# A message-passing layer on one core: its opening in another order, and a one-hot compared out of PSUM instead of SBUF

### Which function is being tuned?

```python
h = jnp.maximum(_layernorm(x, axis=-1), 0.0)
agg = segment_sum(edge_weight[:, None] * h[dst], src, 6250)
agg_e = segment_sum(edge_weight[:, None] * edge_attr, src, 6250)
out = x + concatenate([agg, agg_e], axis=1) @ W + b
```

### What does the change do?

The roots of the variances are taken per part of x, so that `normalize` of one part can run on VectorE between the statistics of later parts; before, one root over all 49 columns followed the last part's statistics. The ends of the index ranges are reduced after part 0 instead of part 1; the two copies that make `src_by_chunk` go from VectorE to GpSimd. The first loads of edges are issued ahead of the stores of g; the table clearings are issued from ScalarE's queue instead of SyncE's. VectorE's first `make_X` no longer waits for all stores of g, and its first `make_S` waits for two of the four. In the loop `make_D` reads its compared column from the PSUM bank `TC_ps` and no longer from the copy in SBUF; a new semaphore `D_set` says that it is done, and TensorE's writes to that bank (`back`, `count_before`) wait for it instead of `T_set`. The product of edge attributes and weights (`weigh_attributes`) moves out of `make_X` to a place behind `add_O`.

```diff
@@ -396,27 +403,32 @@
                 at = sp.value_load(base_i[0:1, bass.ds(m, 1)], min_val=0, max_val=N)
                 sp.dma_start(G_r[0:WIN_R, s, :], g_dram[bass.ds(at, WIN_R), :]).then_inc(rwindow_in[s], 16)
 
+            load_redges(0, 0)
+            load_edges(0, 0)
+            sp.wait_ge(by_chunk_set, 1)
+            sp.dma_start(src_dram.rearrange("(g c) -> g c", c=2 * GROUP), src_by_chunk.rearrange("g r c -> g (r c)")).then_inc(by_chunk_out, 16)
             sp.wait_ge(ends_set, 2)
             for a in range(2):
                 sp.dma_start(ends_dram[a, 0:P].unsqueeze(1), ends[:, a, 0:1]).then_inc(ends_out, 16)
                 sp.dma_start(ends_dram[a, P:P + NG].rearrange("(p r) -> p r", r=2), ends[0:HALF_NG, a, 1:3]).then_inc(ends_out, 16)
-            load_redges(0, 0)
             sp.wait_ge(zeros_set, 1)
-            clear_table(0)
-            sp.wait_ge(by_chunk_set, 1)
-            sp.dma_start(src_dram.rearrange("(g c) -> g c", c=2 * GROUP), src_by_chunk.rearrange("g r c -> g (r c)")).then_inc(by_chunk_out, 16)
+            sp.dma_start(g_dram[NP:NP + P, :], zeros[:, 0:F]).then_inc(g_out, 16)
             sp.wait_ge(ends_out, 64)
             sp.dma_start(ends_bc[:].rearrange("p a g -> p (a g)"), ends_dram.rearrange("a g -> (a g)").partition_broadcast(P)).then_inc(ends_in, 16)
-            clear_table(1)
-            sp.dma_start(g_dram[NP:NP + P, :], zeros[:, 0:F]).then_inc(g_out, 16)
+            load_edge_weights()
+            load_edges(1, 1)
+            sp.wait_ge(by_chunk_out, 16)
+            load_sources(0, 0)
+            load_sources(1, 1)
+            load_redges(1, 1)
+            load_edges(2, 2)
             for i in range(4):
                 sp.wait_ge(g_set, min(-(-cuts[i + 1] // QUAD), QUADS))
-                sp.dma_start(all_at(g_dram, cuts[i], cuts[i + 1]), g_sb[:, cuts[i]:cuts[i + 1], :]).then_inc(g_out, 16)
-            clear_table(2)
+                sp.dma_start(all_at(g_dram, cuts[i], cuts[i + 1]), g_sb[:, cuts[i]:cuts[i + 1], :]).then_inc(g_early_out if i < 2 else g_out, 16)
             sp.wait_ge(bases_set, 1)
             sp.wait_ge(w_out, 32)
-            sp.wait_ge(g_out, 80)
-            sp.wait_ge(by_chunk_out, 16)
+            sp.wait_ge(g_early_out, 32)
+            sp.wait_ge(g_out, 48)
 
             def turn(n, half, par):
                 fixed = isinstance(n, int)
...
             def one(main):
                 def head():
                     if not main:
                         load_redges(0, 0)
-                    load_redges(1, 1)
+                        load_redges(1, 1)
                     for s in range(STEPS):
-                        load_group(s, s)
+                        if not main or s > 2:
+                            load_edges(s, s)
+                        if not main or s > 1:
+                            load_sources(s, s)
                         load_window(s, s)
 
                 one_pass(sp, head, turn, lambda: None, main)
...
+            def clear_table(r):
+                flat = tables[r].rearrange("n f -> (n f)").rearrange("(p h c) -> p h c", p=P, h=8)
+                act.dma_start(flat, zeros[:].unsqueeze(1).to_broadcast([P, 8, ZCOL])).then_inc(table_set[r], 16)
 
...
@@ -492,14 +510,25 @@
                     act.wait_ge(g_ready, q - 1)
                 act.copy(hT_sb[:, q % 2, 0:n, :], hT_ps[q % 2][:, 0:n * P].rearrange("p (t c) -> p t c", c=P)).then_inc(hT_set, 1)
 
+            def roots(i):
+                act.wait_ge(var_set, i + 1)
+                act.sqrt(sigma[:, cuts[i]:cuts[i + 1]], var_eps[:, cuts[i]:cuts[i + 1]]).then_inc(sigma_set, 1)
+
             for q in range(QUADS):
-                if q == G_BANKS:
-                    act.wait_ge(var_set, 1)
-                    act.sqrt(sigma[:], var_eps[:]).then_inc(sigma_set, 1)
+                first, last = starts_part(q), q == QUADS - 1 or starts_part(q + 1)
                 make_h(q)
-                if q >= 1:
+                if first:
+                    roots(part_of(q))
+                else:
                     copy_hT(q - 1)
-            copy_hT(QUADS - 1)
+                if last:
+                    copy_hT(q)
+                if q == 1:
+                    clear_table(0)
+                if q == 4:
+                    clear_table(1)
+                if q == 9:
+                    clear_table(2)
 
...
@@ -630,6 +659,11 @@
 
             pool.wait_ge(b_in, 16)
             for i in range(4):
+                if i == 1:
+                    pool.wait_ge(src_in, 48)
+                    for r in range(2):
+                        last = pool.tensor_copy(src_by_chunk[:, r, :].rearrange("g (k j) -> g k j", k=CH), src_g[:, r, :].rearrange("g (j k) -> g k j", k=CH))
+                    last.then_inc(by_chunk_set, 1)
                 pool.wait_ge(x_in[i], loads_x(i))
                 t0, t1 = cuts[i], cuts[i + 1]
...
+            def normalize(i):
+                dve.wait_ge(sigma_set, i + 1)
+                small(dve.reciprocal(rstd[:, cuts[i]:cuts[i + 1]], sigma[:, cuts[i]:cuts[i + 1]]))
+                for q in range(QUADS):
+                    if part_of(q) != i:
+                        continue
+                    n = min(QUAD, NT - q * QUAD)
+                    t0 = q * QUAD
+                    dve.wait_ge(g_ready, q + 1)
+                    dve.tensor_tensor(g_sb[:, t0:t0 + n, :], g_ps[q % G_BANKS][:, 0:n * P].rearrange("p (t c) -> p t c", c=P),
+                                      rstd[:, t0:t0 + n].unsqueeze(2).to_broadcast([P, n, F]), ALU.mult).then_inc(g_set, 1)
+
             for i in range(4):
                 dve.wait_ge(x_in[i], loads_x(i))
                 tiles = range(cuts[i], cuts[i + 1])
...
                 small(last)
                 dve.tensor_scalar(minus_mean[:, tiles[0]:tiles[-1] + 1], mv[:, tiles[0]:tiles[-1] + 1, 0], -1.0, None, ALU.mult).then_inc(mean_set, 1)
-                if i == 1:
+                dve.tensor_scalar(var_eps[:, tiles[0]:tiles[-1] + 1], mv[:, tiles[0]:tiles[-1] + 1, 1], 1e-5, None, ALU.add).then_inc(var_set, 1)
+                if i == 0:
                     dve.wait_ge(dst_in, 64)
                     dve.tensor_reduce(ends[:, 0, 0:1], dst_r[:], AX.X, ALU.min)
                     dve.tensor_reduce(ends[0:HALF_NG, 0, 1:3], dst_s[:], AX.X, ALU.min).then_inc(ends_set, 1)
                     dve.tensor_reduce(ends[:, 1, 0:1], dst_r[:], AX.X, ALU.max)
                     dve.tensor_reduce(ends[0:HALF_NG, 1, 1:3], dst_s[:], AX.X, ALU.max).then_inc(ends_set, 1)
-                if i == 2:
-                    dve.wait_ge(src_in, 48)
-                    for r in range(2):
-                        last = dve.tensor_copy(src_by_chunk[:, r, :].rearrange("g (k j) -> g k j", k=CH), src_g[:, r, :].rearrange("g (j k) -> g k j", k=CH))
-                    last.then_inc(by_chunk_set, 1)
-            dve.tensor_scalar(var_eps[:], mv[:, :, 1], 1e-5, None, ALU.add).then_inc(var_set, 1)
-
...
-                dve.tensor_tensor(g_sb[:, t0:t0 + n, :], g_ps[q % G_BANKS][:, 0:n * P].rearrange("p (t c) -> p t c", c=P),
-                                  rstd[:, t0:t0 + n].unsqueeze(2).to_broadcast([P, n, F]), ALU.mult).then_inc(g_set, 1)
-            dve.wait_ge(x_bias_set, 1)
-            dve.wait_ge(g_out, 80)
+                if i >= 1:
+                    normalize(i - 1)
+            find_bases()
 
             def make_X(g, n, es, xs):
                 dve.wait_ge(edges_in[es], (n + 1) * 80)
                 after(dve, Ms_ready, g * 2 - 2)
                 dve.tensor_tensor(q_s[:, xs, :], dst_g[:, es, :], base[:, bass.ds(g + TURNS, 1)].to_broadcast([P, CH]), ALU.subtract).then_inc(q_set, 1)
-                dve.tensor_tensor(X_s[:, xs, :, WIN_S:ONE], ea_s[:, es], w_s[:, es, :].unsqueeze(2).to_broadcast([P, CH, D]), ALU.mult)
                 dve.wait_ge(q_set, g + 1)
                 dve.tensor_tensor(X_s[:, xs, :, 0:WIN_S], ramp[:, 0:WIN_S].unsqueeze(1).to_broadcast([P, CH, WIN_S]),
                                   q_s[:, xs, :].unsqueeze(2).to_broadcast([P, CH, WIN_S]), ALU.is_equal).then_inc(X_set, 1)
+
+            def weigh_attributes(es, xs):
+                dve.tensor_tensor(X_s[:, xs, :, WIN_S:ONE], ea_s[:, es], w_s[:, es, :].unsqueeze(2).to_broadcast([P, CH, D]), ALU.mult)
 
...
@@ -821,7 +857,7 @@
                 h, xs = HIS[s + 1] - HIS[s], (par + s) % 2
                 dve.wait_ge(T_set, n * STEPS + s + 1)
                 dve.tensor_tensor(XT[0:SLOTS, xs, 0:h, 0:WIN_R], ramp[0:SLOTS, 0:WIN_R].unsqueeze(1).to_broadcast([SLOTS, h, WIN_R]),
-                                  XT[0:SLOTS, xs, 0:h, WIN_R + V:WIN_R + V + 1].to_broadcast([SLOTS, h, WIN_R]), ALU.is_equal)
+                                  TC_ps[0:SLOTS, 0:h * TC].rearrange("p (h c) -> p h c", c=TC)[:, :, V:V + 1].to_broadcast([SLOTS, h, WIN_R]), ALU.is_equal).then_inc(D_set, 1)
 
             def make_LW(n, par, j):
                 h0, k = HB[j]
...
@@ -879,6 +915,9 @@
                         pick(n + 1, s - 1)
```

(66 more changed lines are left out.)

### Where does the old version spend its time?

The page is one execution under the profiler, slowest core; times in us unless marked ns, Lnnn a source line. Parts: engine busy times, 40 slices in busy tenths (PEclk is TensorE's granted clock), DMA queues, the critical chain, the costliest instruction groups (busy, mean ns, idle before and its releaser), DMA issues.

```text
span 2084.0 us, 44336 instructions
## 1 busy us (share of the span) xinstructions
PE 1737.4 (83%) x14437; PEld 1543.3 (74%) x14437; DVE 1766.5 (85%) x4539; ACT 1089.2 (52%) x2581; POOL 1655.2 (79%) x997
## 2 busy tenths in 40 slices
PE   2588888888888888888889888888888888888871
PEld 1477777777777777777778777777787777777761
DVE  5588898888988988888888888988988889888755
ACT  2365555555555555555555555555555555555520
POOL 4188888888888888888888888888888888888881
PEclk8799999999999999999999999999999999999975
DMA  8655555555555555555555555555555555555437
GB/s 230 212 100 86 82 89 80 83 92 84 92 83 82 91 78 89 87 82 87 87 82 77 91 83 83 91 86 82 91 78 85 91 84 93 83 76 83 57 36 255
DMA packets 302227, 196.94 MB, mean 95 GB/s; under 512 B 111012, under 2 KB 268981, under 8 KB 301480
## 3 DMA queue, kind: packets, MB, share of 16 engines
q0 software_dynamic: 139968, 63.11, 32.5%
q1 hardware_dynamic: 160396, 126.30, 22.3%
q10 hardware_dynamic: 1626, 4.59, 0.7%
HBM read 114.20 MB, written 80.31 MB: 93 GB/s over the span
## 4 chain that ended last, share of the span: by engine, by line
PE 53%; DVE 19%; DMA 9%; issue 9%; POOL 5%; SPq 1%; ACT 1%; POOLq 0%; DVEq 0%; ACTq 0%
PE Mr_ps L1062 15%; PE Or_ps L1072 13%; DVE area_x L832 8%; DMA table<-area_g,index 8%; PE R_ps L1039 8%; PE Ys_ps L1014 7%; PE Ms_ps L1004 6%; POOL table L658 5%; PE TC_ps L1053 3%; DVE OH L818 2%; DVE xb_sb L840 2%; DVE area_x L823 2%; DVE rank L804 1%; DVE area_g L760 1%; DMA area_g<-table 1%
## 5 line engine op out<-in xcount | busy, mean ns | idle before, releaser
L658 POOL DMA_INDIRECT table<-area_g,index x972 | 1634.2, 1681 | 373.3 <-issue 225.0
L1062 PE MATMUL Mr_ps<-area_x 125*128 125x128 f32 x3136 | 472.4, 290 | 207.4 <-DVE area_x L832 202.8
L1062 PEld LDWEIGHTS Mr_ps<-area_x 125*128 125x128 f32 x3136 | 391.9, 193 | 304.7 <-DVE area_x L832 291.5
L840 DVE TENSOR_TENSOR xb_sb<-xb_sb,Or_ps 128x384 f32<-128x384 f32 (+1 forms) x480 | 281.8, 587 | 230.5 <-PE Or_ps L1072 226.7
L1072 PE MATMUL Or_ps<-G_r,area_x 128*128 128x128 f32 x3136 | 446.4, 281 | 16.7 <-DVE xb_sb L840 16.7
L832 DVE SCALAR_TENSOR_TENSOR area_x<-ramp,area_x 125x128 f32<-125x128 f32 x1568 | 451.9, 346 | 0.0
L1039 PE MATMUL R_ps<-OH,pay 128*101 128x512 bf16 (+1 forms) x1920 | 439.4, 337 | 3.2 <-DVE OH L818 2.4
L550 ACT COPY area_x<-Mr_ps 128x384 f32<-128x384 f32 (+1 forms) x480 | 244.6, 510 | 340.0 <-PE Mr_ps L1062 330.0
L1072 PEld LDWEIGHTS Or_ps<-G_r,area_x 128*128 128x128 f32 x3136 | 393.5, 194 | 19.2 <-issue 19.2
L818 DVE TENSOR_SCALAR OH<-wide,pos,valid 128x1226 bf16<-128x1226 f16 x640 | 390.2, 610 | 0.1
L521 ACT COPY area_g<-Ys_ps 128x387 f32<-128x387 f32 x324 | 156.5, 483 | 384.6 <-DMA table<-area_g,index 271.0
(11 more groups left out here) (114 smaller groups left out, 1009.3 us busy)
## 6 DMA issues: line engine op xcount, KB each, us to landing
src_bc<-src_by_chunk_rows SPq DMA_DIRECT2D x162, 384.0 KB
ea_s<-in_edge_attr_dram SPq DMA_DIRECT2D x162, 96.0 KB
table<-area_g,index POOLq DMA_INDIRECT x972, 3.5
ea_r<-in_edge_attr_dram SPq DMA_DIRECT2D x32, 320.0 KB
table<-zeros SPq DMA_DIRECT2D x3, 3136.0 KB, 15.7
G_s<-g_rows SPq DMA_DIRECT2D x162, 32.0 KB, 3.5
area_h<-table SPq DMA_DIRECT2D x7, 448.0 KB, 9.5
area_x<-table SPq DMA_DIRECT2D x7, 448.0 KB, 10.9
```

The source lines that it names most:

```text
L658: pool.indirect_dma_start(tables[r], bass.IndirectOffsetOnAxis(index[:, s, k:k + 1], 0), rows[:, s, k, 0:F], None, bounds_check=bound, oob ...
L840: dve.tensor_tensor(xb_sb[:, h0:h0 + k, :], xb_sb[:, h0:h0 + k, :], Or_ps[:, 0:k * P].rearrange("p (k c) -> p k c", c=P), ALU.add).then_in ...
L1062: last = pe.matmul(Mr_ps[:, i * P:(i + 1) * P], XT[0:SLOTS, (par + s) % 2, h0 + i - HIS[s], 0:P], LW[0:SLOTS, (par + 1 + j) % 2, i, :], st ...
```

### What were the times without the change?

| | |
|---|---|
| time, median of 3 runs | 2087.52 us (2082.59 to 2088.78) |
| the profiled execution's time | 2085.82 us, its span 2084.0 us |
| busy PE / DVE / ACT / POOL | 1737.4 / 1766.5 / 1089.2 / 1655.2 us |
| busy share PE / DVE / ACT / POOL | 83 / 85 / 52 / 79 % |
| mean granted TensorE clock | 0.97 of full |

### What was predicted before the run?

The prediction took GpSimd's scatters to bound the kernel through nearly the whole span. From 2087.5 us it subtracted 22 for the opening and 15 for the loop, tail unchanged, giving 2050 us, range 2028 to 2074.

### Did it help?

Slower: a run takes 1.1% more time than it did.

| | before | after |
|---|---|---|
| time, median | 2085.06 us (4 runs) | 2105.97 us (2104.08 to 2110.03, 4 runs) |
| ratio | | 1.011, 95% interval 1.0088 to 1.0132 |
| span of the profiled execution | 2084.0 us | 2105.1 us |

The account below looks back on a forecast made before the run.

Parts of the forecast that it names:

- GpSimd's scatter bounds the kernel, so the other engines have slack: Nearly the whole span, 98.2 us to past 2037: GpSimd's scatters set the time; ScalarE waits 271.0 us for them.
- Moving the attribute product only shifts slack: Loop: moving the product of edge attributes and weights was given no gain or loss in the sum.
- The one-hot out of PSUM giving back 15 us: Loop: with one dst one-hot input in PSUM, 15 of about 112 us of scatter stretching were to go.
- The opening: Before the first scatter: 12 us of edge loads and most of 9 us of preparation leave the path; 22 us taken.
- The other side: Slow case, 0.04 slower: opening gains nothing, TensorE's one-hot wait surfaces for a tenth, 18 us; 2105 us.
- The sum: Whole kernel: 2087.5 less 22 in the opening and 15 in the loop, with an unchanged tail, gives 2050 us.

### Why was the prediction wrong?

**The main cause.** The loop got slower because one small VectorE instruction, the product of edge attributes and weights (0.35 us), was moved onto the chain that sets the loop's pace. In each step VectorE waits for a block sum of TensorE (`Or_ps`, in PSUM), adds it to the result (`xb_sb`), makes the step's third set of weighted one-hots (`make_LW`) and so releases TensorE's next matmul. The product now stands between the add and that `make_LW`. Before, it ran inside `make_X`, ahead of the add, and VectorE still waited there for `Or_ps`, 0.59 us in the median step. TensorE's wait for this `make_LW` went from 1.04 to 1.31 us in the median, and a turn of five steps from 59.79 to 60.94 us. Four runs show it, each against the kernel before on its own chip: moving the product alone in the kernel before gave 2118.63 us, 1.33% slower; putting it back in the changed kernel gave 2077.59 us, 0.49% faster; one place later, behind `make_LW`, it gave 2079.09 us (ratio 0.9985, 0.9969 to 1.0001); made twice in the new place, 2151.31 us, 3.2% slower, with TensorE's wait at 1.58 us and a turn at 62.39 us. The second copy costs (2151.31 - 2105.97) / 161 steps = 0.28 us a step, across two chips; by the turns it is (62.39 - 60.94) / 5 = 0.29.

**"GpSimd's scatter bounds the kernel, so the other engines have slack": the step that failed.** It was read from a queue that is nearly always occupied: 1634.2 us busy, 373.3 us idle before it, most of it 0.30 us between one scatter and the next, and ScalarE waiting 271.0 us for scatters to be sent. But busy and idle time of one engine add up to the elapsed time whatever bounds the kernel, and a scatter's duration is not its own work alone. The same transfer takes 1546 to 2572 ns, so a full queue does not say what the queue needs. Nor was it always full: between 300 and 1900 us GpSimd waited 61 times, 18.8 us in all, for an index from VectorE. The chain that ended last, which the profile's page follows back from the last instruction, said otherwise for the kernel before (shares of the span):

```profile
PE 53%; DVE 19%; DMA 9%; issue 9%; POOL 5%; SPq 1%; ACT 1%; POOLq 0%; DVEq 0%; ACTq 0%
```

and after the change:

```profile
PE 64%; DVE 23%; issue 7%; DMA 2%; SPq 2%; ACT 1%; ACTq 0%; POOL 0%; DVEq 0%
```

In the chain after, the moved product itself stands with 3% of the span. As argued from these waits, two limits lay close together before: the chain of TensorE and VectorE, and GpSimd's stretched scatters just beside it, so that ScalarE's copies waited for them and four turns took 61.1 to 61.8 us where most took 59.4. A longer chain made the second limit vanish from the waits; the waits of ScalarE's copies between 300 and 1900 us, before and after:

```profile
ACT area_g L521 <- DMA table<-area_g,index: 246.3, 100, 4.1
...
ACT area_g L521 <- PE Ys_ps L1014: 64.2, 64, 2.4
```

```profile
ACT area_g L550 <- PE Ys_ps L1061: 224.5, 157, 2.4
```

With the product put back alone these waits for scatters were back, at 240.8 us. After the change GpSimd did not wait for an index in the loop at all, and it took 60.9 us for thirty scatters, a turn's number. So a queue that never ran dry was there no bound. Why it keeps almost exactly the chain's pace there is argued, not shown: the reading is that its scatters are held up by VectorE's instructions, which repeat once a turn. With the product made twice it was not so; GpSimd ran ahead and then stood 28.2 us waiting for indices within 1000 us.

**"Moving the attribute product only shifts slack": wrong, and the costly sentence.** It put the move at nothing, and no row was read for the slack at its new place. The profile's page had it: VectorE idles ahead of its adds of block sums (230.5 us over the run, nearly all waiting for `Or_ps`) and not at all ahead of `make_LW` (0.0 us).

**The one-hot out of PSUM giving back 15 us: no time came of it.** With the one-hot alone put back to SBUF, the time was 2108.7 us (ratio 1.0084, 1.0059 to 1.011, against 1.011, 1.0088 to 1.0132). The mean scatter was 1707 ns with PSUM and 1700 ns with SBUF. The suspicion had good ground: in the kernel before, by the trace's start times, 31 of the 900 scatters of turns 1 to 30 had the one-hot running 0.2 us after their start, and took 520 ns more than 1550, 16 us in all. With the product put back and the one-hot out of PSUM, 29 scatters met the one-hot there and none was longer for it. But others were: those that met `make_OH` were fewer (192 against 240) and took 350 ns more instead of 260, and 30 that met `make_S` took 614 ns more, where 15 had taken 438. So the mean scatter stayed, 1685 ns against 1681. The size of the relief was near; that nothing else would take its place, and that time would follow, was wrong.

**The opening: right direction, 22 us forecast, 9.8 us measured.** The forecast had the loads leave the path and VectorE's preparation run beside the stores of g, with the stores somewhat earlier than before. The loads left it: `make_S` starts at 72.0 us and no longer behind the edge loads, at 81.5. The stores came later. The first two parts of g were ready at 47.0 us, but SyncE's queue first waited 8.8 us for the ends of the index ranges to land and then issued 23 loads, from 37.4 to 65.1 us at 1.2 us each; only then went all four stores, and the last one landed at 77.0 us instead of 68.9. Two routes hung on them. `make_S` writes where the first parts of g lie, so it waited for two of the stores, and from it to the first scatter it took 16.3 us (72.0 to 88.4), nearly as long as before (81.5 to 98.2, 16.7 us): this part of the preparation could start no earlier than the second store let it. And the first window load waited for all four and went out at 78.1 us, as late as before (78.3). So the step that failed was the time of the stores, 8.1 us later where the forecast had them earlier; which of the two routes then held the first scatter was not separated. The gain itself is known to about 2 us: in five runs with this opening the first scatter started at 86.6 to 90.4 us. With the copies of `src_by_chunk` back on VectorE it started at 84.4 us, in one run.

**The other side.** The slow case was given 2105 us, which is the measured time, by two mechanisms that did not occur: the opening did gain, and with the wait for the one-hot taken out the time stayed (2108.7 us). That the number agrees is luck.

**The sum.** -9.8 us in the opening, +30.9 us in the run of scatters, 0 at the end: +21.1 us, where -37 had been forecast. That the end stayed equal is in part chance, since the time behind the last scatter's start was 41.7 to 69.1 us in the other runs.

### What carries over to other kernels?

A queue that never runs dry is not yet the bound: look whether its instructions' durations are their own or are stretched by a neighbour, and what the chain of waits goes through. In an engine that works in written order, an instruction moved by one place can cost most of its duration in every step (0.28 us of 0.35 here) or next to nothing: put work that nobody waits for ahead of a wait, never between the wait's end and the instruction that releases the other engine. Loads moved ahead of stores in one in-order queue delay the stores by their issue time, here 23 loads of 1.2 us.

### What did the hardware show that was not expected?

VectorE's tensor_scalar on 12 elements a partition took 13.34 us in the opening of the changed kernel, while GpSimd ended a copy (at 25.0 us) and ran its three additions back to back:

```profile
24.20 13.34 DVE L772 TENSOR_SCALAR minus_mean<-mv 128x12 f32<-128x12 f32 x1
24.93 12.58 POOL L669 TENSOR_TENSOR xb_sb<-area_x,b_sb 128x1536 f32<-128x1536 f32 x3
37.46 0.16 DVE L773 TENSOR_SCALAR var_eps<-mv 128x12 f32<-128x12 f32 x1
```

It ended where the third addition ended, at 37.5 us; the next one of its kind took 0.16 us. In the four other runs with the copies on GpSimd it took 12.03 to 13.64 us and ended 0.03 us behind the third addition each time. With the copies on VectorE the same instruction took 0.53 us, and the two copies behind it, 1.58 us in the kernel before, took 6.24 us beside GpSimd's last addition. The Trainium skill's page "SBUF — State Buffer", section "Who interferes with whom", says that VectorE in a two-port mode, which a tensor_scalar can enter, contends with GpSimd for one pair of ports, that whoever comes first holds it for the whole instruction, and that the other one blocks fully. The trace agrees with the blocking, and shows one instruction held through three; in which mode the instruction ran, no run here shows.

The other way round, scatters are longer when they meet certain VectorE instructions. In turns 1 to 30 of the kernel before, by start times, 240 scatters had a `make_OH` running 0.2 us after their start and took 260 ns more than 1550 in the mean; 65 found VectorE idle there and took 9 ns more. After the change, 54 that found `make_S`, a tensor_tensor with both inputs in SBUF, took 759 ns more. The one-hot, also a tensor_tensor, made 31 scatters of the kernel before longer by 520 ns with both inputs in SBUF, and with one input in PSUM none of the 29 that met it with the product put back, nor of the 51 with the product made twice.
